# Reordering the end of a fused two-layer decoder: gathering, summary projections and the last exponential

### What is the reference?

```python
# x: (8, 56, 256), ctx: (8, 1500, 256)
x = x + _L0_attn_ref(_layernorm(x), ...)
x = x + _L0_xattn_ref(_layernorm(x), ctx, mask, ...)   # 16 heads over 1500 context tokens
x = x + _L0_ffn_ref(_layernorm(x), ...)                # 8-bit activations, ternary weights, Hadamard
x = x + _L1_attn_ref(_layernorm(x), ...)               # sequence is the batch of 8, 4 key/value heads
x = x + _L1_xattn_ref(_layernorm(x), ctx, ...)         # y = Z + mean(proj of a scan over ctx); layernorm
x = x + _L1_ffn_ref(_layernorm(x), W1, W2)             # rounded hidden values, gelu
...
# in _L1_attn_ref
probs = softmax(where(causal, q @ k.T * scale, -inf)); attn = probs @ v; out = attn @ weight_proj.T
# in _L1_xattn_ref
x = kv @ W_in.T + b_in; states = scan(s -> K * s + x); proj = states @ W_out.T + b_out
summary = proj.mean(axis=1); y = Z + summary; return norm(y) * gamma + beta
```

### Which lines change?

The third tile's products are added up on VectorE (`halve`, `gather`) and no longer on GpSimd. Its two summary projections move from round 45 to behind the last scores, into another PSUM bank. The last layer norm of the first two tiles moves by one round. In the tail, the last block's weighing, the first hidden tile's clip, the second tile's first hidden half and the third tile's turn are placed elsewhere, the counts of `keep_warm` differ, and the fourth tile's softmax exponential on ScalarE stands ahead of the third tile's hidden moves.

```diff
         wscr = scratch[:, 0:DC * UT].rearrange("p (c t) -> p c t", c=DC)
+        wend = scratch[:, FF:FF + DC * UT].rearrange("p (c t) -> p c t", c=DC)
         wb6 = sb("wb6", [P, 2 * UPB, DC])
...
         def hidden_count(t, half):
-            return 1 + t + 2 * half if t < 2 else 5 + half
+            return {(0, 0): 1, (0, 1): 2, (1, 1): 3, (1, 0): 4, (2, 0): 5, (2, 1): 6}[t, half]
 
...
                     root(6, t)
+                if o == 13:
                     root(7, t)
...
 
-            pool.wait_ge(s_att, 1)
-            nc.gpsimd.tensor_tensor(prod[:, 0:2 * D], prod[:, 0:2 * D], prod[:, 4 * D:6 * D], ALU.add).then_inc(s_pool, 1)
-            pool.wait_ge(s_pool, 1)
-            nc.gpsimd.tensor_tensor(prod[:, 0:2 * D], prod[:, 0:2 * D], prod[:, 2 * D:4 * D], ALU.add).then_inc(s_pool, 1)
-            pool.wait_ge(s_pool, 2)
-            nc.gpsimd.tensor_tensor(acc, prod[:, 0:D], prod[:, D:2 * D], ALU.add).then_inc(s_acc, 1)
             root(5, 2)
...
                     nc.scalar.activation(xbe[:, m, :].rearrange("p (b s) -> p b s", s=S),
-                                         (A0 if t == 3 else T1)[:, 2 * m:2 * m + 2].unsqueeze(2).to_broadcast([P, 2, S]), ACT.Identity,
+                                         (T1, T1, A1, A0)[t][:, 2 * m:2 * m + 2].unsqueeze(2).to_broadcast([P, 2, S]), ACT.Identity,
                                          bias=binS[:, m:m + 1], scale=1.0 / T2).then_inc(s_xbe, 1)
 
             def move_sy(t):
                 act.wait_ge(s_sy, t + 1)
-                nc.scalar.activation(sysb[:, :], (A1 if t == 3 else T1)[0:TT, 0:D], ACT.Copy).then_inc(s_sye, 1)
+                nc.scalar.activation(sysb[:, :], (A1 if t >= 2 else T1)[0:TT, 0:D], ACT.Copy).then_inc(s_sye, 1)
 
...
                     act.wait_ge(s_init, 7)
-                act.wait_ge(s_z, hidden_count(t, 1))
+                act.wait_ge(s_z, 2 * t + 2)
                 nc.scalar.activation(hz[t], hz[t], ACT.Relu, bias=low[:, 0:1]).then_inc(s_zl, 1)
...
                     move_xq2T(t)
-                if o == 9:
+                if o == 9 and t < 2:
                     move_xbe(t)
...
                     softmax_exp(t)
+                if o == 9 and t < 2:
                     move_sy(t)
...
             move_ctxT(3)
+            move_xbe(2)
+            move_sy(2)
             move_h(0, 0)
-            move_h(1, 0)
             move_gB(3)
...
             move_h(1, 1)
-            floor_h(1)
-            act.wait_ge(s_zl, 2)
-            nc.scalar.activation(hz[1], hz[1], ACT.Relu, bias=low[:, 1:2], scale=-1.0).then_inc(s_zh, 1)
-            act.wait_ge(s_zh, 1)
-            nc.scalar.activation(hz[1], hz[1], ACT.Identity, bias=low[:, 2:3], scale=-1.0).then_inc(s_z1, 1)
             for half in range(2):
...
             gelu(0)
-            gelu(1)
+            move_h(1, 0)
+            back()
             move_tw(3)
+            floor_h(1)
             act.wait_ge(s_qkv, 5)
             nc.scalar.activation(kv1[:, :, 6:8, :].rearrange("p k b e -> p b k e"),
                                  pvb[0:TT, 0:D].rearrange("p (b k e) -> p b k e", b=2, k=2), ACT.Copy).then_inc(s_kve, 1)
-            back()
             move_x7T(2)
             move_xbe(3)
+            act.wait_ge(s_zl, 2)
+            nc.scalar.activation(hz[1], hz[1], ACT.Relu, bias=low[:, 1:2], scale=-1.0).then_inc(s_zh, 1)
+            act.wait_ge(s_zh, 1)
+            nc.scalar.activation(hz[1], hz[1], ACT.Identity, bias=low[:, 2:3], scale=-1.0).then_inc(s_z1, 1)
+            softmax_exp(3)
+            nc.scalar.preload_act_table(ACT.Gelu_apprx_tanh)
             move_h(2, 0)
             act.wait_ge(s_var[6], 3)
             move_sy(3)
-            softmax_exp(3)
-            nc.scalar.preload_act_table(ACT.Gelu_apprx_tanh)
             move_h(2, 1)
+            gelu(1)
             move_aT(3)
...
                     dve.wait_ge(s_wb, 2 * u - 1 + c)
-                nc.vector.tensor_tensor_reduce(out=wscr[:, c, :], in0=ctxs[u % 3][:, c, :], in1=cw[:, (u % UPB) * UT:(u % UPB + 1) * UT],
+                nc.vector.tensor_tensor_reduce(out=(wscr if u < B * UPB - 1 else wend)[:, c, :], in0=ctxs[u % 3][:, c, :], in1=cw[:, (u % UPB) * UT:(u % UPB + 1) * UT],
                                                scale=1.0, scalar=0.0, op0=ALU.mult, op1=ALU.add,
...
                 n = 2 * t + 2
-                last = (nc.vector.tensor_tensor(prod[:, 0:n * D].rearrange("p (m r d) -> p m r d", r=4, d=16),
+                link(nc.vector.tensor_tensor(prod[:, 0:n * D].rearrange("p (m r d) -> p m r d", r=4, d=16),
                                              p1[:, 0:16 * n].rearrange("p (m r) -> p m r", r=4).unsqueeze(3).to_broadcast([TT, 4 * n, 4, 16]),
                                              kv1[:, 1, 0:n, :].rearrange("p b (k d) -> p (b k) d", d=16).unsqueeze(2).to_broadcast([TT, 4 * n, 4, 16]),
                                              ALU.mult))
-                if t == 2:
-                    last.then_inc(s_att, 1)
-                else:
-                    link(last)
-
-            def gather(t):
+
+            def halve(t):
 
                 if t == 3:
                     link(nc.vector.tensor_tensor(prod[:, 0:4 * D], prod[:, 0:4 * D], prod[:, 4 * D:8 * D], ALU.add))
+                if t == 2:
+                    link(nc.vector.tensor_tensor(prod[:, 0:2 * D], prod[:, 0:2 * D], prod[:, 4 * D:6 * D], ALU.add))
                 if t >= 1:
                     link(nc.vector.tensor_tensor(prod[:, 0:2 * D], prod[:, 0:2 * D], prod[:, 2 * D:4 * D], ALU.add))
+
+            def gather(t):
                 nc.vector.tensor_tensor(acc, prod[:, 0:D], prod[:, D:2 * D], ALU.add).then_inc(s_acc, 1)
...
                     attend(t)
+                    halve(t)
                     gather(t)
                 if o == 12:
                     add_summary(t)
                     scale_summary(t)
-                if o == 13:
-                    normalise7(t)
 
...
                     add_proj(t)
-                if o == 12:
+                if o == 13:
                     add_normalised(t)
+                    normalise7(t)
 
...
             attend(2)
-            weigh(B * UPB - 1, 0)
+            halve(2)
             clip(PAIRS - 2)
-            weigh(B * UPB - 1, 1)
+            gather(2)
             clip(PAIRS - 1)
             take_raw(7)
             divide(3)
             add_proj(2)
-            keep_weighted(B - 1)
+            weigh(B * UPB - 1, 0)
             centre_delta(3)
...
                 butterfly(3, k)
-            dve.wait_ge(s_zl, 1)
-            nc.vector.tensor_scalar(hz[0], hz[0], 65535.0, -32768.0, ALU.min, ALU.add).then_inc(s_hq, 2)
             scale_summary(2)
...
             link(nc.vector.tensor_scalar_mul(qs[:, 8, 3:4], qs[:, 5, 3:4], wm128[0:TT, 2:3]))
+            dve.wait_ge(s_zl, 1)
+            nc.vector.tensor_scalar(hz[0], hz[0], 65535.0, -32768.0, ALU.min, ALU.add).then_inc(s_hq, 2)
             for half in range(2):
...
             normalise4(3)
+            weigh(B * UPB - 1, 1)
+            keep_weighted(B - 1)
             dve.wait_ge(s_qkv, 4)
...
             attend(3)
+            halve(3)
             gather(3)
...
                     for c in range(DC):
-                        last = nc.tensor.matmul(T1[:, 2 * m:2 * m + 2], mats_sb[:, WIN, c, m * P:(m + 1) * P], wbar[:, c, 2 * t:2 * t + 2],
+                        last = nc.tensor.matmul((A1 if t == 2 else T1)[:, 2 * m:2 * m + 2], mats_sb[:, WIN, c, m * P:(m + 1) * P], wbar[:, c, 2 * t:2 * t + 2],
                                                 start=(c == 0), stop=(c == DC - 1))
                 last.then_inc(s_xb, 1)
 
             def project_out(t):
                 pe.wait_ge(s_xbe, 2 * t + 2)
-                nc.tensor.matmul(T1[0:TT, 0:D], minus[:, :], bias2[:, D:2 * D], start=True, stop=False)
+                bank = A1 if t == 2 else T1
+                nc.tensor.matmul(bank[0:TT, 0:D], minus[:, :], bias2[:, D:2 * D], start=True, stop=False)
                 for c in range(DC):
-                    last = nc.tensor.matmul(T1[0:TT, 0:D], xbe[:, c, :], mats_sb[:, WOUT, c, :], start=False, stop=(c == DC - 1))
+                    last = nc.tensor.matmul(bank[0:TT, 0:D], xbe[:, c, :], mats_sb[:, WOUT, c, :], start=False, stop=(c == DC - 1))
                 last.then_inc(s_sy, 1)
 
             def turn_attended(t):
                 pe.wait_ge(s_acc, t + 1)
-                pe.wait_ge(s_sye, t + 1)
+                if t < 2:
+                    pe.wait_ge(s_sye, t + 1)
                 for c in range(DC):
...
             def hidden(t, half):
-                if half == 0:
-                    pe.wait_ge(s_x7e, t + 1)
+                pe.wait_ge(s_x7e, t + 1)
                 if t == 0:
...
                     turn_x4(t)
-                if o == 9:
+                if o == 9 and t < 2:
                     project_in(t)
...
                     project_qkv(t)
-                if o == 9:
+                if o == 9 and t < 2:
```

(25 more changed lines are left out.)

### What did one profiled run look like?

One profiled execution on the slowest core, in us unless ns is written; L12 is line 12 of the kernel. 1 busy time (PEld: TensorE's weight loads), 2 busy tenths in 40 slices (PEclk: granted clock), 3 DMA queues, 4 the chain that ended last, 5 costly groups with the idle time before them and its releaser, 6 DMA issues. The chain is left out here.

```text
span 487.0 us, 16313 instructions
## 1 busy us (share of the span) xinstructions
PE 463.7 (95%) x7028; PEld 403.8 (83%) x7033; DVE 353.9 (73%) x755; ACT 303.6 (62%) x577; POOL 26.3 (5%) x48
## 2 busy tenths in 40 slices
PE   7999999999979999999999989999989999787996
PEld 3999999999859888888888878888878888574865
DVE  6666887887647774586966786977786978786673
ACT  4777787878646566666675656676657575465402
POOL 2000000000101000000000110000110000310010
PEclk9999999999999999999999999999999999998899
DMA  6467452200501112111111111111111100000001
GB/s 193 146 236 244 141 165 86 66 13 22 227 1 45 45 45 84 49 45 45 45 45 45 45 45 45 45 45 45 45 45 45 44 4 3 3 0 3 0 1 38
DMA packets 12235, 30.85 MB, mean 63 GB/s; under 512 B 1666, under 2 KB 4867, under 8 KB 11396
## 3 DMA queue, kind: packets, MB, share of 16 engines
q1 hardware_dynamic: 11716, 29.08, 18.6%
q0 software_dynamic: 192, 0.51, 0.3%
q10 hardware_dynamic: 256, 0.23, 0.1%
HBM read 29.35 MB, written 0.46 MB: 61 GB/s over the span
## 5 line engine op out<-in xcount | busy, mean ns | idle before, releaser
L1450 PE MATMUL psa<-wkv,cx 128*125 128x256 f32 x552 | 74.9, 285 | 1.0 <-ACT smem L650 0.7
L1440 PE MATMUL psb<-cx,wkv 128*128 128x500 f32 x276 | 74.6, 405 | 0.0
L1450 PEld LDWEIGHTS psa<-wkv,cx 128*125 128x125 f32 x552 | 69.5, 186 | 3.1 <-ACT smem L650 0.8
L1440 PEld LDWEIGHTS psb<-cx,wkv 128*128 128x128 f32 x276 | 48.3, 188 | 11.5
L1514 PE MATMUL psa<-qb,kx 32*125 32x112 f32 x1536 | 55.0, 279 | 2.2 <-ACT shared L651 1.1
L985 DVE TENSOR_SCALAR shared<-shared,top 125x896 f32<-125x896 f32 x48 | 31.9, 707 | 28.4 <-ACT shared L651 28.1
L1514 PEld LDWEIGHTS psa<-qb,kx 32*125 32x125 f32 x1536 | 46.5, 183 | 6.7 <-issue 3.3
L503 ACT ACTIVATE vmem<-psa 125x512 f32<-125x512 f32 x43 | 25.7, 598 | 30.3 <-PE psa L1450 30.3
L1359 PE MATMUL psa<-cx 128*128 128x448 f32 x192 | 43.0, 373 | 0.4 <-DVE cx L789 0.4
L650 ACT ACTIVATE shared<-psa 125x448 f32<-125x448 f32 x24 | 13.1, 545 | 43.2 <-PE psa L1514 43.2
L985 DVE TENSOR_SCALAR smem<-smem,top 125x896 f32<-125x896 f32 x48 | 30.7, 682 | 10.0 <-ACT smem L651 9.9
(11 more groups left out here) (338 smaller groups left out, 850.6 us busy)
## 6 DMA issues: line engine op xcount, KB each, us to landing
ring<-ctx_t_dram SPq DMA_DIRECT2D x24, 500.0 KB, 3.5
whd<-wqk_dram SPq DMA_DIRECT2D x16, 256.0 KB, 2.7
qb<-wvp_dram SPq DMA_DIRECT2D x8, 256.0 KB, 2.9
whd<-wo_dram SPq DMA_DIRECT2D x16, 128.0 KB, 2.9
wraw<-w_dram SPq DMA_DIRECT2D x2, 1024.0 KB, 5.7
mats_sb<-mats_dram SPq DMA_DIRECT2D x1, 1536.0 KB, 8.7
wraw<-gate_dram SPq DMA_DIRECT2D x1, 1024.0 KB, 6.5
wraw<-up_dram SPq DMA_DIRECT2D x1, 1024.0 KB, 7.2
```

The lines of the kernel that those rows point to most:

```text
L1440: last = nc.tensor.matmul(bank[:, 0:UT], wkv[a][:, 0, c, m * P:(m + 1) * P], cx[b][u % 2][:, c, :], start=(a == b and c == 0), stop=(a == ...
L1450: last = nc.tensor.matmul(bank[0:CT, t * D:(t + 1) * D], cx[b][u % 2][:, c, a0:a0 + CT], wkv[a][:, 1, c, :], start=(a == b and c == 0), st ...
```

### How long did it take before?

| | before |
|---|---|
| median of 3 runs | 487.75 us (486.6 to 489.08) |
| the profiled execution | 489.02 us, span 487.0 us |
| busy TensorE, VectorE, ScalarE, GpSimd | 463.7, 353.9, 303.6, 26.3 us |
| granted TensorE clock, mean of the run | 0.993 |
| granted clock, 442 to 448 us and 454 to 460 us | 0.72 and 0.72 |

### Faster or slower?

Run time went down by 1.4%.

The changed kernel takes 481.24 us (median of 4 runs, 479.93 to 481.4) against 487.95 us for the kernel before: the ratio is 0.9858, with a 95% interval of 0.9827 to 0.9888. The profiled execution took 479.93 us with a span of 478.1 us, at a mean granted TensorE clock of 0.996; the one of before took 489.02 us at 0.993. This pair of traces lies 8.9 us apart. At the same mean clock of 0.993 three other runs of the changed kernel have spans of 479.4 to 479.6 us, 7.4 to 7.6 us under the 487.0 us of before.

The account below looks back on a forecast made before the run. TensorE was taken to set the main loop's time, with the change acting on the last scores and the tail, where three engines share one chain. 1.7 + 0.6 + 3.5 = 5.8 us off 487.75 gave 482.0 us, range 479.5 to 485.0.

Parts of the forecast that it names:

- the end of the scores: Last scores: third tile's adds off GpSimd, unstretched clips and fewer TensorE projections bring the last clip earlier; gain 1.7 us.
- the quantisation: Tail: the 0.63 us clip of the first hidden tile goes behind the scale ScalarE waits for; gain 0.6 us.
- the last softmax: Tail: exponential ahead of hidden moves gives 2.6 us back, with TensorE reaching the turn earlier; 3.5 us for the stretch.
- the moved norms: Norms placed a round later: they lie under TensorE's work, so they gain nothing.
- The 0.3 us that the moved projection and weighing were to take back: After the last scores: projection among the turned tiles and one weighing of 0.69 us cost 0.3 us of the gain.
- The further gain that the forecast only named: Quantisation: more than 0.6 us possible if TensorE keeps its full clock in the down projection; no size given.
- a condition: Last softmax: to use the earlier exponential, TensorE must also reach the turn of the gathered values before 467.44 us.
- The way to slower that the forecast named: Final quarters: fewer warming matmuls drop the clock, matmuls and 3.6 us before them about double, giving 492 us; slower: chance 0.04.

### Why the total came out, and which steps did not

The change makes the kernel 6.7 us faster (487.95 to 481.24 us), close to the 482.0 us forecast. That the total came so near is in part luck. The forecast had three stretches in its sum, 1.7 us at the end of the scores, 0.6 us at the quantisation and 3.5 us at the last softmax, and put the moved norms at nothing. Beside what the clock gave in this pair of traces, those stretches brought 0.79, 0.57 and 2.46 us, 3.8 us where 5.8 were forecast, and the norms, worth 2.5 us or more, made up for it. The main cause is that TensorE, which was 95% busy, waits less for VectorE and has less queued ahead of the work that counts, in three places:

- two waits for a copy on VectorE in rounds 25 and 37: 2.5 us (the norms moved alone in the kernel before), 2.5 to 3.2 us (put back alone in the changed one);
- the fourth tile's last attention, where TensorE's own queue ahead of the gathered values became shorter: 2.5 us beside what the clock gave;
- the end of the scores, where two of VectorE's clips no longer run beside GpSimd's adds and TensorE has two projections less to do: 1.85 us up to the last clip, of which the clock took 1.0 us back.

**"The norms a round later lie under TensorE's work: nothing." This step failed.** It was worth more than any other edit that was tried alone. The forecast took it that TensorE sets the time of the main loop and that VectorE's order there is free. But in rounds 25 and 37 VectorE came to the copy that TensorE needed only behind four instructions of a finished tile's norm (1.28 us in the first), and TensorE waited 1.14 and 1.15 us. With the norms alone moved in the kernel before, both waits vanish and the span falls by 2.5 us at the same mean clock (484.0 to 484.8 against 486.7 to 487.0 us at 0.993). With the norms alone put back in the changed kernel, the waits return at 1.16 and 1.15 us, and at a mean clock of 0.993 the span is 482.1 us against 479.4 to 479.6. Both waits stand in the trace of the kernel before.

**The end of the scores: 1.7 us forecast, 0.79 us in the traces.** The mechanism was right and the size of VectorE's part too: from the scores of round 45 to the end of the last clip are 14.88 us before (404.95 to 419.83) and 13.03 us after (402.21 to 415.24), 1.85 us where 2.0 were forecast. The third tile's additions cost VectorE the 1.8 us that were estimated (0.69, 0.69 and 0.42 us). The two clips no longer beside GpSimd's adds take 1.28 us and not 2.40. In the kernel before, the second of the two took 1.70 us beside an add of 1.54 us, where a clip alone takes 0.68 us. The moved summary projections had a part too: the last scores start 8.15 us behind round 45's and not 10.37 us. No run moved the gathering or the projections alone, so the slowing is read from the traces, and how the 1.85 us divide is open. The Trainium skill's page "SBUF — State Buffer" says, under "SBUF: two separate sides", that VectorE and GpSimd share one pair of ports as an exclusive lock. The 1.70 us of the second clip fit that, but no run here shows that the lock is the reason. What was missed is TensorE: it was done sooner, stood idle for 1.78 us behind the last scores, the granted clock of 412 to 418 us fell to 0.72, and the last two groups of weighted values took 1.46 and 1.72 us. With seven warming matmuls in that gap they took 1.11 us each at a clock of 1.00, and the copy behind them came 1.04 us sooner after the last scores. From round 45's scores to the copy the gain is then 1.83 us (15.60 before, 13.77 with the gap filled). The 0.3 us that the moved projection and weighing were to take back did not show: 3.53 us of lead at the copy were still 3.50 us at the next quantisation scale (429.18 to 425.68 us).

**The quantisation: 0.6 us forecast, 0.57 us in the traces**, as the first hidden tile's clip of 0.63 us was put behind the scale; no run moved it alone. The further gain that the forecast only named is in the two traces, but it is not shown to come from the change. The down projection took 1.22 us, not 1.92, at a clock of 1.00 against 0.72 in the window of before, and the stretch from the scale to the query projection took 7.34 us, not 8.11. In two runs of the kernel before with nothing altered on TensorE up to there (the exponential moved; six warming matmuls fewer as well) the clock stayed at 1.00, the down projection took 1.15 us and the stretch 7.33 and 7.34 us. So these 0.77 us depend on where the clock falls in a run. In the four traces of the changed kernel, as it is or with one edit put back or added, it did not fall there (1.22 us each); whether that is the change's doing is open.

**The last softmax: 3.5 us forecast, 4.04 us in the traces; the reason given for most of it failed.** The forecast put 2.6 us on the exponential being issued ahead of the hidden moves. That wait did fall from 2.97 to 0.49 us, but its place is not what brought the time: with the exponential alone moved in the kernel before, the wait falls to 0.49 us as well and the time stays (ratio 1.0004, 0.9971 to 1.0037), as the gathered values then lie ready for 2.8 us until TensorE has run through its queue. With the exponential alone put back in the changed kernel the span is 479.5 us at a mean clock of 0.993, against 479.4 to 479.6 us with it ahead, because ScalarE is through with the moves before the scores are there. What set the turn was TensorE's queue, which the forecast had as a condition and not as the cause. From the query projection to the turn are 17.61 us before and 13.57 us after, and the 4.04 us between them fall into three parts:

- 1.58 us to the 16.03 us of the kernel before with the exponential alone moved, where the third tile's hidden half ran at full clock (2.04 us where it took 3.45), so that this part is again a matter of where the clock fell;
- 1.30 us to the 14.73 us with six warming matmuls fewer as well;
- 1.16 us to the changed kernel, where the third tile's hidden half starts 3.07 us behind the query projection (444.96 to 448.03) and not 4.13 (448.90 to 453.03 with six warming matmuls fewer); the earlier turn and table load ahead of it were not tried by themselves.

In the changed kernel both sides arrive together: VectorE ends the gathered values at 458.23 us, and TensorE ends the hidden part ahead at 458.26.

**The clock is part of the 8.9 us between the two traces.** A granted clock of 0.72 over 6 us means that TensorE ran part of them at the lower of its two levels, 1.2 and not 2.4 GHz. Before, it did so in the down projection and the hidden half, 442 to 448 and 454 to 460 us (0.72 each); after, from 412 to 418 us alone (0.72). With no fall at all, at a mean of 1.0, the kernel before has a span of 484.8 us and the changed one with its gap filled 477.2 and 477.3, so about 7.5 us are left where the clock has no part. The parts come close to that: 2.74 us up to round 45's scores, 1.83 us to the copy with the gap filled, 0.57 us to the scale and 2.46 us in the last attention are 7.6 us. The way to slower that the forecast named, a clock falling through the final quarters, did not come in the profiled run: their matmul groups take 2.04, 1.06, 1.06 and 3.62 us in both traces, and the granted clock from 454 to 478 us is 1.00 after the change.

### What carries over to other kernels?

An engine that is 95% busy can still have single waits that count, and each is found by searching its whole timeline, and not only the tail, for idle time and what ended it: two waits of 1.15 us in the middle were worth 2.5 us or more here. Before a long wait on one engine is counted as a gain, look at when the next engine could take the result: VectorE's 2.97 us were worth nothing while TensorE's queue ended 1.9 us behind VectorE's result. And when a gap behind a burst of matmuls grows, look at the length of the matmuls after it: here 1.0 of the 1.85 us saved ahead of it went there. Before a shorter matmul is counted as a gain, see whether it is as short in other runs of the kernel before.

### What did the runs show of the hardware that was not expected?

The granted clock is not the same from run to run of one program, and neither are the places where it falls. The kernel before had mean clocks from 0.983 (spans of 490.6 to 490.9 us) to 1.0 (484.8 us) over 25 runs. Two runs of one and the same TensorE program show the places: with the whole change the gate projection took 0.96 and 0.95 us, and with the exponential alone put back on ScalarE it took 1.62 and 1.70 us, the granted clock from 424 to 430 us being 1.00 and 0.83. In both, the clock had fallen to 0.72 from 412 to 418 us, behind the idle times of 1.12 and 1.78 us around the last scores. A difference of 1 us between two single runs can therefore be the clock alone.
